# Score matmuls that read one quadrant of 32 partitions per head

### What is the reference?

```python
# plain attention of layer 0
scores = jnp.einsum('bhqd,bhkd->bhqk', q, k) / np.sqrt(HEAD_DIM)
attn = jax.nn.softmax(scores, axis=-1)
out = jnp.einsum('bhqk,bhkd->bhqd', attn, v)
# relative attention of layer 0
p = (pe @ wp).reshape(2 * Ss - 1, H, HD)
ac = jnp.einsum('bihd,bjhd->bhij', q, k)
bd_full = jnp.einsum('bihd,phd->bhip', q, p)
bd = bd_full[:, :, jnp.arange(Ss)[:, None], rel]      # rel = i - j + Ss - 1
att = jax.nn.softmax((ac + bd) * scale, axis=-1)
attn_out = jnp.einsum('bhij,bjhd->bihd', att, v).reshape(Bs, Ss, Ds) @ wo
```

### Which lines change?

Queries and keys of head h now lie in partitions 32h to 32h+31: the parts of 8 features in three blocks, the negated maximum and a one in the fourth. A score matmul reads those 32 partitions alone; `kmask` and the GpSimd step that made it are gone, and `krep` has three buffers. Prob steps follow the order `PROBS`. In a relative max step the position matmul comes first and the 32-row one last. The maxima are transposed to all 128 partitions and added into `qrep` by VectorE; before, ScalarE copied 32 rows. Rot matmuls read 32 rows too.

```diff
+PROBS = ((0, 1), (0, 0), (0, 2), (0, 3), (1, 2), (1, 0), (1, 1), (1, 3),
+         (2, 3), (2, 0), (2, 1), (2, 2), (3, 0), (3, 1), (3, 2), (3, 3))
...
-                elif what == "mask":
-                    pool.wait_ge(pair_free, PAIR["rep", g, 0] + 1)
-                    settle()
-                    for h in range(HG):
-                        ins = pool.tensor_scalar(kmask[:, HG * (g % 3) + h, :], krep[:, :], headmask[:, h:h + 1],
-                                                 1.0, ALU.mult, ALU.mult)
-                    ins.then_inc(mask_ready, 1)
...
-                    if g:
-                        act.wait_ge(mask_ready, g)
-                    act.activation(qrep[0:96, g % 3, :], pair[0:96, 0, :], ACT.Copy)
-                    act.activation(krep[0:96, :], pair[0:96, 1, :], ACT.Copy).then_inc(pair_free, 1)
+                    act.activation(qrep[:, g % 3, :], pair[:, 0, :], ACT.Copy)
+                    act.activation(krep[:, g % 3, :], pair[:, 1, :], ACT.Identity, bias=col(C_ONE)).then_inc(pair_free, 1)
...
                     if i >= NPROB:
-                        act.wait_ge(pv_done, i // 4 - NPROB // 4 + 1)
+                        act.wait_ge(pv_done, 2 * ((i - NPROB) // 8) + 2)
...
-                elif what == "shift":
-                    act.wait_ge(misc_full, MISC[step] + 1)
-                    act.activation(qrep[96:P, g % 3, :], misc[0:32, :], ACT.Copy).then_inc(misc_free, 1)
...
-                    head = HEADS_OF[g] * HG + n
-                    q = qrep[0:96, g % 3, :]
-                    pe.matmul(pair[:, 0, :], wpu[0:96, head, 0:P], q, start=True, stop=True)
-                    pe.matmul(pair[:, 1, :], wpu[0:96, head, 64:192], q, start=True, stop=True).then_inc(pair_full, 1)
+                    own = slice(32 * n, 32 * n + 32)
+                    w, q = wpu[own, HEADS_OF[g], :], qrep[own, g % 3, :]
+                    pe.matmul(pair[:, 0, :], w[:, 0:P], q, start=True, stop=True)
+                    pe.matmul(pair[:, 1, :], w[:, 64:192], q, start=True, stop=True).then_inc(pair_full, 1)
...
                     h, t = n // TT, n % TT
-                    ins = pe.matmul(ring1[:, r % 2, :], qrep[0:96, g % 3, t * P:(t + 1) * P],
-                                    kmask[0:96, HG * (g % 3) + h, :], start=True, stop=not rel(g))
+                    own = slice(32 * h, 32 * h + 32)
                     if rel(g):
-                        ins = pe.matmul(ring1[:, r % 2, :], u_hi[:, u_of(g), h, t * P:(t + 1) * P],
-                                        pos_hi[:, :], start=False, stop=True)
-                    ins.then_inc(ring1_full, 1)
+                        pe.matmul(ring1[:, r % 2, :], u_hi[:, u_of(g), h, t * P:(t + 1) * P], pos_hi[:, :],
+                                  start=True, stop=False)
+                    pe.matmul(ring1[:, r % 2, :], qrep[own, g % 3, t * P:(t + 1) * P], krep[own, g % 3, :],
+                              start=not rel(g), stop=True).then_inc(ring1_full, 1)
...
-                        ins = pe.transpose(misc[0:32, t * P:(t + 1) * P], negmax[:, g % 2, t, :], ident[:, :])
+                        ins = pe.transpose(misc[:, t * P:(t + 1) * P], negmax[:, g % 2, t, :, :].rearrange("p h c -> p (h c)"), ident[:, :])
...
-                    t, h = n // HG, n % HG
+                    t, h = PROBS[n]
+                    own = slice(32 * h, 32 * h + 32)
-                    ins = pe.matmul(ring2[:, r % 2, :], kmask[:, HG * (g % 3) + h, at_keys], qrep[:, g % 3, :],
+                    ins = pe.matmul(ring2[:, r % 2, :], krep[own, g % 3, at_keys], qrep[own, g % 3, :],
                                     start=True, stop=not rel(g))
...
-                    pe.wait_ge(ring2_free, RING2["prob", g, HG * n + HG - 1] + 1)
+                    pe.wait_ge(ring2_free, RING2["prob", g, 8 * (n // 2) + 7] + 1)
...
+                elif what == "shift":
+                    misc_filled(step)
+                    dve.tensor_tensor(qrep[:, g % 3, :], qrep[:, g % 3, :].bitcast(F32), misc[:, :], ALU.add)\
+                        .then_inc(misc_free, 1)
```

More of the change, by code:

```diff
@@ L53 @@
 TILES1 = TOKENS // P + E1
-TABLES_PLACE = (16 + NPROB + 3 * HG + 3 + 8 + 1 + 4 + 1 + 2 + 1) * T + 2 * TT * 32
+TABLES_PLACE = (16 + NPROB + 3 + 3 + 8 + 4 + 1 + 2 + 1) * T + 2 * TT * P
 LAP_PLACE = 118 * P
@@ L109, in attention_steps @@
         put(16 * g - 27, "rep", g)
-        put(16 * g - 27, "mask", g)
         for h in range(HG):
@@ L204, in build @@
         ident = sb("ident", [P, P])
-        strip = sb("strip", [P, NG, 9, 32], F32R)
-        headmask = sb("headmask", [P, HG])
+        pick = sb("pick", [P, 4, NG, P], F32R)
         iota = sb("iota", [P, E0])
@@ L220, in build @@
         w_rt = sb("w_rt", [P, E1])
-        wpu = sb("wpu", [P, 4 * HG, 192], F32R)
+        wpu = sb("wpu", [P, NG, 192], F32R)
         cols = sb("cols", [P, 24])
@@ L241, in build @@
         pool_spare = sb("pool_spare", [P, 1])
-        (u_hi, u_lo, probs, kmask, qrep, q_hi, q_lo, k_hi, k_lo, krep, negmax, rot_a, rot_b, o_sb, on_tm, out_tm,
+        (u_hi, u_lo, probs, krep, qrep, q_hi, q_lo, k_hi, k_lo, negmax, rot_a, rot_b, o_sb, on_tm, out_tm,
          x_in, xn, z_tm, hT0, hT1, rden, src, x2_tm, xk, sg0, eqt, mask0, m8, i8, base0,
-         _, pm_f, pos_f, wpart, colrows,
+         _, pm_f, pos_f, colrows,
          keys, vals, gate_up, down_w, xinT, hT, key_t, y_tm, chosen, hop,
@@ L252, in build @@
             [("u_hi", [P, 2, HG, T], F32R), ("u_lo", [P, 2, HG, T], F32R),
-             ("probs", [P, NPROB, T], F32), ("kmask", [P, 3 * HG, T], F32R), ("qrep", [P, 3, T], F32R),
+             ("probs", [P, NPROB, T], F32), ("krep", [P, 3, T], F32R), ("qrep", [P, 3, T], F32R),
              ("q_hi", [P, 2, T], F32R), ("q_lo", [P, 2, T], F32R), ("k_hi", [P, 2, T], F32R),
-             ("k_lo", [P, 2, T], F32R), ("krep", [P, T], F32), ("negmax", [P, 2, TT, 32], F32),
+             ("k_lo", [P, 2, T], F32R), ("negmax", [P, 2, TT, HG, 32], F32),
              ("rot_a", [P, 2, T], F32), ("rot_b", [P, 2, T], F32), ("o_sb", [P, T], F32),
@@ L262, in build @@
              ("m8", [P, TT, 8], F32), ("i8", [P, TT, 8], U32), ("base0", [P, TT, E0], F32)],
-            [("prep_place", [P, 8, T], F32), ("pm_f", [P, P], F32), ("pos_f", [P, T], F32), ("wpart", [P, NG, 192], F32),
+            [("prep_place", [P, 8, T], F32), ("pm_f", [P, P], F32), ("pos_f", [P, T], F32),
              ("colrows", [16, P], F32)],
@@ L312, in build @@
         bias_read = sem("bias_read")
-        wpu_ready = sem("wpu_ready")
         act_prep = sem("act_prep")
@@ L335, in build @@
         hi_ready = sem("hi_ready")
-        mask_ready = sem("mask_ready")
         usum_ready = sem("usum_ready")
@@ L412, in build @@
         out_stored = sem("out_stored")
-        (C_BQ, C_BK, C_GA, C_BA, C_G1, C_B1, C_BQK, C_GM0, C_GM1, C_BE0, C_BE1, C_LW, C_LB, C_Z, C_LN5, C_HALF, C_S1, C_S2) = range(18)
+        (C_BQ, C_BK, C_GA, C_BA, C_G1, C_B1, C_BQK, C_GM0, C_GM1, C_BE0, C_BE1, C_LW, C_LB, C_Z, C_LN5, C_HALF, C_S1, C_S2, C_ONE) = range(19)
         R_BV, R_BO, R_G2, R_B2 = range(4)
@@ L448, in up_turn @@
             return 6 * r + j
-        ACT_FIRST = ((ident[:, :], io["eye"]), (pm_f[:, :], io["wp"]), (headmask[:, :], io["headmask"]),
+        ACT_FIRST = ((ident[:, :], io["eye"]), (pm_f[:, :], io["wp"]),
                      (w_att[:, 1, 0:P], io["wq"]), (w_att[:, 1, P:2 * P], io["wk"]))
@@ L454, in build @@
                      (rows[:, R_BO, :], io["b_out"].partition_broadcast(P)))
-        SP_LOADS = ((krep[96:P, :], io["ones_rows"]), (pos_f[:, :], io["pos"]), (cos_t[:, :], io["cos"]))
+        SP_LOADS = ((pos_f[:, :], io["pos"]), (cos_t[:, :], io["cos"]))
         LATE_LOADS = ((w_o[:, 0, :], io["w_out"]), (w_o[:, 1, :], io["wo"]),
@@ L598, in _ @@
             pool.memset(vext[:, :, :, :, :], 0.0).then_inc(pool_prep, 1)
-            pool.memset(negmax[:, :, :, :], 0.0).then_inc(pool_prep, 1)
+            pool.memset(negmax[:, :, :, :, :], 0.0).then_inc(pool_prep, 1)
             pool.memset(cums[:, 0, :], 0.0).then_inc(pool_prep, 1)
@@ L619, in _ @@
                     power(NORM[step], 2 * TT)
-                    if g == 0:
-                        pool.wait_ge(first_loaded, N_FIRST * 16)
-                        pool.wait_ge(act_prep, 3)
-                        for h in range(HG):
-                            ins = pool.tensor_scalar(wpu[:, :, :].rearrange("p (g h) c -> p g h c", h=HG)[:, :, h, :], wpart[:, :, :],
-                                                     headmask[:, h:h + 1], 1.0, ALU.mult, ALU.mult)
-                        ins.then_inc(wpu_ready, 1)
                 elif what == "ln2_stats" and n == 2:
                     power(NORM[step], TT)
-                elif what == "mask":
-                    pool.wait_ge(pair_free, PAIR["rep", g, 0] + 1)
-                    settle()
-                    for h in range(HG):
-                        ins = pool.tensor_scalar(kmask[:, HG * (g % 3) + h, :], krep[:, :], headmask[:, h:h + 1],
```

(44 more changed lines are left out.)

### What did one profiled run look like?

One profiled execution on the slowest core, in us unless ns is written; L12 is line 12 of the kernel. 1 busy time (PEld: TensorE's weight loads), 2 busy tenths in 40 slices (PEclk: granted clock), 3 DMA queues, 4 the chain that ended last, 5 costly groups with the idle time before them and its releaser, 6 DMA issues.

```text
span 2176.7 us, 29137 instructions
## 1 busy us (share of the span) xinstructions
PE 1895.7 (87%) x9518; PEld 1248.9 (57%) x9518; DVE 1353.0 (62%) x2827; ACT 1127.2 (52%) x1956; POOL 939.6 (43%) x1115
## 2 busy tenths in 40 slices
PE   4999899999989998999899999989996794777584
PEld 2665576556656655665566556656663783444353
DVE  5556756675676567656855675666644345888643
ACT  1454555555555555554555555555555342888721
POOL 4332445254433544352535154433623346777224
PEclk9999999999999999999999999999998796888787
DMA  1000000000000000000000000000022772111033
GB/s 47 1 1 6 1 7 12 8 3 11 8 6 3 11 13 1 6 12 9 1 8 12 7 3 11 8 0 4 10 67 77 212 204 81 48 48 47 16 79 108
DMA packets 89711, 66.11 MB, mean 30 GB/s; under 512 B 11405, under 2 KB 81818, under 8 KB 89562
## 3 DMA queue, kind: packets, MB, share of 16 engines
q1 hardware_dynamic: 71866, 39.11, 6.4%
q0 software_dynamic: 10496, 21.58, 3.3%
q10 hardware_dynamic: 7200, 3.54, 0.6%
HBM read 35.67 MB, written 28.53 MB: 29 GB/s over the span
## 4 chain that ended last, share of the span: by engine, by line
PE 62%; DVE 15%; POOL 9%; issue 6%; SPq 4%; ACT 2%; DMA 2%; POOLq 0%; DVEq 0%; ACTq 0%
PE ring L1011 10%; PE acc L1051 10%; PE ring L1034 8%; PE ring L1038 5%; PE ring L1039 5%; PE ring L1040 5%; POOL yg L691 5%; DVE negmax L1478 4%; PE ring L1014 3%; DVE rot_a L1469 2%; DVE rot_b L1470 2%; PE misc L949 2%; SPq L518 2%; POOL xs L698 1%; PE misc L956 1%
## 5 line engine op out<-in xcount | busy, mean ns | idle before, releaser
L1478 DVE TENSOR_REDUCE negmax<-ring 128x1 f32<-128x512 f32 x1024 | 693.6, 687 | 444.9 <-PE ring L1011 250.1
L752 ACT ACTIVATE probs<-ring 128x512 f32<-128x512 f32 x1024 | 604.0, 597 | 609.9 <-PE ring L1040 408.7
L1011 PE MATMUL ring<-kmask,qrep 96*128 96x512 f32 x1024 | 456.0, 445 | 74.0 <-DVE negmax L1478 72.3
L1034 PE MATMUL ring<-qrep,kmask 128*128 128x512 f32 x1024 | 417.5, 408 | 10.5 <-ACT probs L752 8.8
L1011 PEld LDWEIGHTS ring<-kmask,qrep 96*128 96x128 f32 x1024 | 194.0, 189 | 284.8 <-DVE negmax L1478 156.0
L594 POOL TENSOR_TENSOR pool_spare<-neghalf 128x1 f32<-128x1 f32 x64 | 12.4, 194 | 585.4 <-ACT krep L745 583.1
L640 POOL TENSOR_TENSOR rot_a<-rot_a,rot_b 128x512 f32<-128x512 f32 x128 | 163.7, 1279 | 211.5 <-DVE rot_b L1470 211.0
L1051 PE MATMUL acc<-probs,vext 128*9 128x512 f32 x2048 | 250.6, 608 | 0.0
L1034 PEld LDWEIGHTS ring<-qrep,kmask 128*128 128x128 f32 x1024 | 195.6, 191 | 66.7 <-ACT qrep L761 14.8
L645 POOL TENSOR_TENSOR u_lo<-rot_a,u_hi 128x512 fp32r<-128x512 f32 x128 | 165.7, 1294 | 99.0 <-ACT u_hi L757 99.0
L1014 PE MATMUL ring<-pos_hi,u_hi 128*128 128x512 f32 x512 | 203.9, 398 | 0.0
(11 more groups left out here) (307 smaller groups left out, 2763.8 us busy)
## 6 DMA issues: line engine op xcount, KB each, us to landing
ys<-y_tm SPq DMA_DIRECT2D x40, 256.0 KB, 2.6
zin<-xs SPq DMA_DIRECT2D x120, 64.0 KB, 2.1
zin<-xs SPq DMA_DIRECT2D x40, 66.0 KB, 1.9
zin<-xs ACTq DMA_DIRECT2D x40, 64.0 KB, 2.4
xs<-zeros SPq DMA_DIRECT2D x33, 64.0 KB, 1.6
x_in<-in_x SPq DMA_DIRECT2D x8, 256.0 KB, 2.8
xs<-xk,slots POOLq DMA_INDIRECT x128, 2.3
yg<-ys,slots POOLq DMA_INDIRECT x128, 2.6
```

The costliest lines, as they stand in the source:

```text
L752: act.activation(probs[:, i % NPROB, :], ring2[:, i % 2, :], ACT.Exp, scale=float(HD) ** -0.5).then_inc(ring2_free, 1)
L1011: ins = pe.matmul(ring1[:, r % 2, :], qrep[0:96, g % 3, t * P:(t + 1) * P], kmask[0:96, HG * (g % 3) + h, :], start=True, stop=not rel(g))
L1034: ins = pe.matmul(ring2[:, r % 2, :], kmask[:, HG * (g % 3) + h, at_keys], qrep[:, g % 3, :], start=True, stop=not rel(g))
L1478: dve.tensor_reduce(negmax[:, g % 2, t, h:h + 1], ring1[:, r % 2, :], AX.X, ALU.max, negate=True).then_inc(ring1_free, 1)
```

### How fast was the old version?

| | before |
|---|---|
| time, median of 3 | 2172.53 us (2171.01 to 2173.28) |
| time of the profiled execution | 2178.49 us, span 2176.7 us |
| PE busy | 1895.7 us (87%) |
| DVE busy | 1353.0 us (62%) |
| ACT busy | 1127.2 us (52%) |
| POOL busy | 939.6 us (43%) |
| granted PE clock, mean | 0.947 |
| chain that ended last | PE 62%, DVE 15%, POOL 9%, issue 6% |

### Faster or slower?

New time over old: 1.157, so slower.

The changed kernel takes 2514.38 us (median of 4 runs, 2509.32 to 2520.13) against 2172.91 us: 1.157 times the time before, 95% interval 1.153 to 1.160, or 341 us more. Nearly all of it lies in the attention stage: the last prob step starts 1671.9 us into the execution before and 2009.4 us into it now, and what comes behind it lasts about 500 us in both.

What follows compares the result with a forecast made beforehand. The prediction took TensorE to bound the attention stage. It summed 2172.5 us, 17 us for switching form net of hidden matmuls, and 6 us for VectorE's additions to about 2195 us, range 2050 to 2280 us.

Steps and rivals of the forecast that it cites:

- 0.02 us per slot: Attention slots with a relative step, about 860 of 1024: each comes out about 0.02 us longer, near +17 us in all.
- TensorE bounds the stage: Attention stage between 300 and 600 us: TensorE busy 284.74 of 300 us, VectorE 194.15, so time follows TensorE's queue.
- two quadrants run at once: Two 32-row matmuls on different quadrants overlap, as pv matmuls on different column strips do; hiding one saves 0.23 us.
- the price of going in and out: TensorE entering and leaving the split form in a slot with a relative step: 0.20 us more, read from pv matmuls.
- 0.05 us for weights: In each slot with a relative step, the quadrants' weights are not loaded ahead: 0.05 us, an estimate.
- The step in: TensorE going from full matmuls into pv: 0.32 us from start to start in place of 0.23.
- the step behind the first full matmul: TensorE after pv: the first matmul after it took 0.34 us in place of 0.23.
- the full clock of the stage: Attention stage between 300 and 600 us: TensorE's busy time was read at full clock; no term for a lower one.
- plain slots: Attention slots with no relative step: they could save more, but VectorE's reduction per slot sets the pace there.
- VectorE's 64 additions of the maxima: New VectorE work, 128x512 each, about 0.68 us apiece, 44 us; an eighth counted, 6 us.

### Why was the prediction wrong?

The forecast was 2195 us (range 2050 to 2280), a small loss; measured were 2514.38 us against 2172.91 us. The sign was right, but it hung on 0.02 us per slot, the difference of two terms of about 0.23 us each, and the loss came out fifteen times as large; what made it large was not in the sum.

**The main cause.** Score matmuls that contract 32 rows, mixed with full ones of 128 rows. Such score matmuls stand in each of TensorE's slots, one in the "prob" step and one in the "max" step; the steps of relative groups have full matmuls with positions beside them, those of plain groups have not. With those put back to 128 rows, together with the masked key copies that they need, and the rest of the change kept, the kernel took 2202.54 us. They cost in two ways: the array pays for going into the split form and back in nearly every slot (about 106 to 124 us at full clock, by slot lengths), and TensorE's granted clock fell to half for 527 us of the attention stage, against 27 us before, which costs about 216 us, an estimate. That the clock costs time is shown by adding work: with two redundant full matmuls in each of 492 slots with a plain prob step, 984 in all, the clock of the stage went from 0.86 to 0.99, the time stayed at 2513.81 us, and the 512 slots with a relative prob step, where nothing was added, took 1013 us in place of 1092; with one redundant matmul in each the whole took 2457.77 us. What lowers the grant in the 32-row form stays open.

**Right: TensorE bounds the stage, and two quadrants run at once.** TensorE's share of the chain that ended last is 73%. Score matmuls on different quadrants of 32 rows start 3 ns apart (median), the two "rot" matmuls of a head, which make rotated queries and read one quadrant, 0.34 us. The Trainium skill, "TensorE: Matmul & The Clock Gate", Part 3, says that matmuls of different row groups overlap with starts about 4 ns apart; the trace agrees within 1 ns.

**Mis-sized: the price of going in and out.** The forecast priced one excursion, out of full matmuls into the 32-row form and back, at 0.20 us, plus 0.05 us for weights, against one matmul of 0.23 us hidden, so 0.02 us in each of about 860 slots with a relative step (there are 836). With 32-row matmuls in the prob pass alone, where nothing is hidden, slots got 0.38 to 0.39 us longer; in the changed kernel, with a second one hidden, 0.14 to 0.15 us longer. No run separates a cost of the weights, and the forecast had no number behind its 0.05 us. The step in (0.32 us, 0.09 over the normal 0.23) and the step behind the first full matmul (0.34, 0.11 over) were read rightly from the pv matmuls, the products with the values; the step out, 0.42 us or 0.19 over, was put at nothing. More than half of it could have been read before: the forecast's line merges 16 pv matmuls and hides where the last ones start. A narrower window of the kernel before shows the last four alone:

```profile
610.26 0.61 PE L1051 MATMUL acc<-probs,vext 128*9 128x512 f32 x4
610.80 0.50 PE L1011 MATMUL ring<-kmask,qrep 96*128 96x512 f32 x1
```

The last of the four starts 0.02 us behind the first, so the step to the full matmul is 0.52 us, 0.11 us more than the 0.41 us between groups of four. With it the forecast would have had 0.13 us per slot. The Trainium skill, "TensorEngine Tiling (Array Packing)", Key Properties, states that a change of tiling mode, not of the tile alone, drains TensorE. The trace agrees, and gives it a size: about 0.1 us going in, 0.2 us coming out and 0.1 us for the matmul after that. Behind a rot pair, the second of two on one quadrant, coming out took 0.32 us, only 0.09 over.

**Missing: the clock.** The forecast took the full clock of the stage (1.00 between 300 and 600 us) as given, for a change that makes the array do less in the same time. At half clock slots are 1.7 times as long (1.450 against 0.860 us with a plain prob and a relative max step). No term of the sum stood for this, and by the estimates it is about twice the price of switching. Switching alone does not account for it: with at least as many excursions but the max pass in full form the clock stayed at 0.97 and the kernel took 2482.5 us, 32 us less than the changed one, though its slots with a relative step are 0.23 us longer at full clock.

**Right as far as it went: plain slots.** Where both steps are plain the forecast expected no gain, VectorE setting the pace. The 168 of them took 217 us in all before and 252 us now, and 28 of the 54 falls of the clock lie in them.

**Mis-sized: the rest.** VectorE's 64 additions of the maxima were counted with 6 us, the rot matmuls with nothing. With the score matmuls alone back at 128 rows, the rest of the change costs 28 us (1.0125 times before, interval 1.0106 to 1.0143). VectorE's additions last 678 ns each, as forecast (0.68 us). A rot pair reads one quadrant twice: no overlap, and an excursion of its own where no 32-row score matmul stands beside it. How much of the 28 us is which stays open.

**The sum.** 106 to 124 us for switching, about 216 us for the clock and up to 28 us for the rest make 350 to 368 us; 341 were measured. The first two are estimates, and the rot pairs stand in the first and the last term.

### What carries over to other kernels?

One pair of small matmuls between full ones hides 0.23 us and pays 0.38 us. By these prices a run of small matmuls has to hide at least two to pay for its excursion; no run here shows such a case. Before such a change, read the step out of an existing split from single records, and count the switches. And when a change thins the work of an engine whose clock depends on what it does, put a price on the lower clock: here, by the estimates, it cost about twice what the switches did, and redundant matmuls won part of it back.

### What did the runs show that I had not expected?

The granted clock fell with TensorE little idle in the records. In the 4 us before each of the 54 falls they show it busy for 3.4 us (median), with no idle time longer than about 0.5 us in the middle case; before the 7 falls of the kernel before, for 2.2 us, with one idle time of 1.8 us. Busy time in the profile covers the longer steps, since a record of a 32-row matmul (0.50 us) outlasts the step out (0.42 us), so a stretch with 292.58 of 300 us busy ran at 0.86 of the clock. Redundant full-array matmuls made the kernel faster: 492 of them took 57 us off 2514 us.
